# Graph kernel: counting edge chunks node-major, two chunks at a time in three PSUM banks

**Profiler page.** One profiled execution on the slowest core, in us unless ns is written; L12 is line 12 of the kernel. 1 busy time (PEld: TensorE's weight loads), 2 busy tenths in 40 slices (PEclk: granted clock), 3 DMA queues, 4 the chain that ended last, 5 costly groups with the idle time before them and its releaser, 6 DMA issues.

```text
span 1522.1 us, 36514 instructions
## 1 busy us (share of the span) xinstructions
PE 1258.1 (83%) x12042; PEld 1104.7 (73%) x12042; DVE 845.9 (56%) x3005; ACT 669.8 (44%) x1849; POOL 1112.7 (73%) x1150
## 2 busy tenths in 40 slices
PE   2456898999989899998589888888888389998997
PEld 2245887898888798887578788878887256676675
DVE  3985454567655575565255455545544335665565
ACT  2866665666667657665144225423431011121121
POOL 7667777777777777776677777777777757777773
PEclk9956999999999999898799999999999679898897
DMA  3232555456655545657678868877875624354432
GB/s 103 81 91 64 160 169 166 117 151 190 175 166 159 155 132 168 185 169 195 197 191 223 229 183 222 239 217 187 233 206 131 162 60 103 97 125 116 116 92 64
DMA packets 248262, 235.43 MB, mean 155 GB/s; under 512 B 137443, under 2 KB 207512, under 8 KB 247173
## 3 DMA queue, kind: packets, MB, share of 16 engines
q1 hardware_dynamic: 206853, 148.54, 34.9%
q0 software_dynamic: 41216, 84.48, 21.3%
HBM read 173.22 MB, written 59.68 MB: 153 GB/s over the span
## 4 chain that ended last, share of the span: by engine, by line
PE 59%; POOL 13%; issue 12%; DVE 6%; DMA 5%; ACT 3%; ACTq 1%; SPq 1%; DVEq 0%; POOLq 0%
PE ps_product L2077 26%; POOL ring_parts L1029 13%; PE ps_banks L2011 7%; PE ps_banks L2034 7%; PE ps_pack L2051 7%; PE ps_banks L2015 2%; PE ps_banks L2039 2%; DMA ring_parts<-node_table,packed_src 2%; ACT adjacency L1188 1%; ACT packed_T L1231 1%; DMA src_raw<-in_src_dram 1%; PE ps_banks L2120 1%; PE ps_pack L2059 1%; PE ps_banks L2216 1%; DMA ring_parts<-node_table,src_idx 1%
## 5 line engine op out<-in xcount | busy, mean ns | idle before, releaser
L1029 POOL DMA_INDIRECT ring_parts<-node_table,src_idx x880 | 854.2, 971 | 293.2 <-issue 277.5
L2077 PE MATMUL ps_product<-adjacency,table_parts 128*128 128x232 bf16 x4116 | 497.4, 269 | 11.7 <-DVE acc L1604 11.7
L2077 PEld LDWEIGHTS ps_product<-adjacency,table_parts 128*128 128x128 bf16 x4116 | 396.8, 102 | 24.7 <-DVE acc L1604 12.9
L1188 ACT CAST adjacency<-ps_banks 128x550 f32 x448 | 299.1, 668 | 223.4 <-PE ps_banks L2039 187.5
L1231 ACT COPY packed_T<-ps_pack 67x64 f32 x832 | 174.0, 209 | 279.9 <-PE ps_pack L2051 173.7
L1029 POOL DMA_INDIRECT ring_parts<-node_table,packed_src x216 | 205.5, 952 | 79.6 <-issue 64.3
L2034 PE MATMUL ps_banks<-code_onehot,lo_onehot 128*128 128x300 bf16 x896 | 200.9, 310 | 25.8 <-ACT adjacency L1188 22.6
L2011 PE MATMUL ps_banks<-onehot,ring_parts 128*128 128x64 f32 x992 | 145.9, 296 | 38.3 <-issue 33.4
L2011 PEld LDWEIGHTS ps_banks<-onehot,ring_parts 128*128 128x128 f32 x992 | 136.1, 213 | 46.3 <-issue 45.5
L1569 DVE TENSOR_TENSOR acc<-acc,ps_banks 128x64 f32 x220 | 48.6, 221 | 215.7 <-PE ps_banks L2011 107.6
L1578 DVE TENSOR_SCALAR code_onehot<-code_iota,code_T 128x600 bf16<-128x600 bf16 x448 | 160.9, 383 | 0.3 <-issue 0.2
(11 more groups left out here) (281 smaller groups left out, 1492.6 us busy)
## 6 DMA issues: line engine op xcount, KB each, us to landing
kept_tiles<-adjacency SPq DMA_DIRECT2D x84, 406.0 KB
adjacency<-kept_tiles SPq DMA_DIRECT2D x84, 406.0 KB
edge_in<-in_edge_attr_dram SPq DMA_DIRECT2D x207, 128.0 KB
ring_parts<-node_table,src_idx POOLq DMA_INDIRECT x880
packed_attr<-packed_T SPq DMA_DIRECT2D x8, 864.0 KB
adjacency<-packed_attr SPq DMA_DIRECT2D x6, 1152.0 KB, 9.6
node_table<-row_space SPq DMA_DIRECT2D x49, 96.0 KB
table_parts<-node_table SPq DMA_DIRECT2D x7, 672.0 KB
```

The lines of the kernel that those rows point to most:

```text
L1029: gps.indirect_dma_start(to, None, table[c], bass.IndirectOffsetOnAxis(index, 0)).then_inc(gathered[s], 16)
L1188: nc.scalar.copy(adjacency[:, b, :, bass.ds(at, n)].rearrange("p (t b) n -> p t b n", t=2), chunk_banks(m).rearrange("p t (b n) -> p t b n ...
L2077: product = mm(ps_product[:, 0:COLS], table_parts[:, k, part, :], adjacency[:, buffer_of(c, tile), k, :], start=(k == 0 and part == 0), st ...
```

**Starting point.**

- median of 3 runs: 1525.01 us
- profiled execution: 1523.99 us, span 1522.1 us
- TensorE busy: 1258.1 us (83%), mean granted clock 0.91
- GpSimd busy: 1112.7 us (73%)
- VectorE busy: 845.9 us (56%)
- ScalarE busy: 669.8 us (44%)

**Reference program.**

```python
def _gcn_conv(x, W, b, src, dst, n):
    x = x @ W
    norm = dinv[src_f] * dinv[dst_f]            # from node degrees, with self loops
    msg = x[src_f] * norm[:, None]
    return segment_sum(msg, dst_f, num_segments=n) + b

h = relu(layernorm(x))
x = x + gcn(gcn(h, W1, b1), W2, b2)             # pass 1 and pass 2
h = relu(layernorm(x))
W = (silu(edge_attr @ mlp_w1 + mlp_b1) @ mlp_w2 + mlp_b2) * C[:, None]
agg = segment_sum((h @ lin1_w)[src] * W, dst) / count      # pass 3
x = x + silu(agg @ lin2_w + lin2_b) @ lin_w + lin_b
```

**Modification.** The code of a chunk is laid out with the destination outside and the 50 source blocks inside, so that a chunk's count is 12 columns of 50 in PSUM, each in 64 places, eight to a bank. Two chunks stand in three banks, 23 columns, with their common column once: column 11 takes from both. One pair is five products, cut where a bank ends, in place of four products a chunk (two in the first chunk of a tile). There is one set of three banks where there were two sets of two; TensorE waits for the copies of the pair before, and ScalarE copies both chunks once the pair is counted. Slots hold whole pairs, and the second and third pair come later among the products of the slot. `adjacency` keeps its size.

```diff
-HIGH = 25
+HIGH = 50
+PAIR_COLS = 24
+BANK_COLS = 8
...
     def place_build(plan, number, start, slots):
-        for i, part in enumerate(spread(TILE_CHUNKS, slots)):
-            plan.onehots[start + i] = [(number * TILE_CHUNKS + q, BUILT[number], q) for q in part]
+        for i, part in enumerate(spread(TILE_CHUNKS // 2, slots)):
+            plan.onehots[start + i] = [(number * TILE_CHUNKS + q, BUILT[number], q)
+                                       for pair in part for q in (2 * pair, 2 * pair + 1)]
...
-        def chunk_banks(m):
-
-            return ps_count[:, m % 2 * 2:m % 2 * 2 + 2, 0:HIGH * SPAN]
+        def pair_columns(first, n):
+
+            return ps_banks[:, 0:PAIR_COLS // BANK_COLS, :].rearrange("p t e -> p (t e)").rearrange(
+                "p (c b) -> p c b", c=PAIR_COLS)[:, first:first + n, 0:HIGH]
...
-                act.wait_ge(chunk_counted, m + 1)
+                act.wait_ge(chunk_counted, m - m % 2 + 2)
                 wait(act, chunk_copied, m)
-                nc.scalar.copy(
-                    adjacency[:, b, :, bass.ds(at, n)].rearrange("p (t b) n -> p t b n", t=2),
-                    chunk_banks(m).rearrange("p t (b n) -> p t b n", n=SPAN)[:, :, :, 0:n]
-                ).then_inc(chunk_copied, 1)
+                nc.scalar.copy(adjacency[:, b, :, bass.ds(at, n)],
+                               pair_columns(m % 2 * (SPAN - 1), n).rearrange("p n b -> p b n")
+                               ).then_inc(chunk_copied, 1)
...
-                        for chunk, column in counted[0:1]:
+                        for chunk, column in counted[0:2]:
                             copy_chunk(b, *chunk, column)
                         for q in packs[0:1]:
                             pack_out(q)
-                        for chunk, column in counted[1:2]:
-                            copy_chunk(b, *chunk, column)
                         for chunk, column in counted[2:]:
                             copy_chunk(b, *chunk, column)
...
-            def count_chunk(m, tile, q):
-
-                pe.wait_ge(chunk_onehot, m + 1)
+            def count_pair(m, tile, q):
 
                 def left(n):
                     return lo_onehot[:, n // CHUNKS % LO_SETS, :, n % CHUNKS]
-                wait(pe, chunk_copied, m - 1)
-                for half in range(2):
-                    last = mm(chunk_banks(m)[:, half, :], left(m),
-                              code_onehot[:, m % CODE_SETS, half * HIGH * SPAN:(half + 1) * HIGH * SPAN],
-                              start=True, stop=(q == 0))
-                for half in range(2) if q else ():
-                    shared = code_onehot[:, (m - 1) % CODE_SETS, half * HIGH * SPAN:(half + 1) * HIGH * SPAN]
-                    last = mm(chunk_banks(m)[:, half, :].rearrange("p (b n) -> p b n", n=SPAN)[:, :, 0], left(m - 1),
-                              shared.rearrange("p (b n) -> p b n", n=SPAN)[:, :, SPAN - 1], start=False, stop=True)
-                last.then_inc(chunk_counted, 1)
+
+                def count(n, span, at, start, stop):
+                    code = code_onehot[:, n % CODE_SETS, span[0] * HIGH:span[1] * HIGH]
+                    return mm(pair_columns(at, span[1] - span[0]), left(n),
+                              code.rearrange("p (n b) -> p n b", b=HIGH), start=start, stop=stop,
+                              skip_group_check=True)
+                pe.wait_ge(chunk_onehot, m + 2)
+                wait(pe, chunk_copied, m)
+                cut, own = BANK_COLS, SPAN - 1
+                count(m, (0, cut), 0, True, q == 0)
+                if q:
+                    count(m - 1, (own, SPAN), 0, False, True)
+                count(m, (cut, SPAN), cut, True, False)
+                count(m + 1, (0, 2 * cut - own), own, False, True)
+                count(m + 1, (2 * cut - own, SPAN), 2 * cut, True, True).then_inc(chunk_counted, 2)
...
                         sum_window(c, n)
                         for chunk in counted[0:1]:
-                            count_chunk(*chunk)
+                            count_pair(*chunk)
                         for q in packs[0:1]:
                             pack(q)
                         for piece in pieces[:third]:
                             multiply(c, *piece)
-                        for chunk in counted[1:2]:
-                            count_chunk(*chunk)
                         for piece in pieces[third:2 * third]:
                             multiply(c, *piece)
-                        for chunk in counted[2:]:
-                            count_chunk(*chunk)
+                        for chunk in counted[1:2]:
+                            count_pair(*chunk)
                         for q in packs[1:]:
                             pack(q)
                         for piece in pieces[2 * third:]:
                             multiply(c, *piece)
+                        for chunk in counted[2:]:
+                            count_pair(*chunk)
```

More of the change, by code:

```diff
@@ L111, in gnn_kernel @@
     QUADS = -(-NB // 4)
-    CODES = 2 * HIGH * SPAN
+    CODES = HIGH * SPAN
     HALF_SPAN = SPAN // 2
@@ L117, in gnn_kernel @@
     assert PG % PIECE == 0 and TILE_STEP * TILES == NG and HALVES[1] * TILE_STEP * CHUNKS <= 512 and PT % CHUNKS == 0 and R == 64 and NT <= 512
-    assert NB <= 2 * HIGH and HIGH * SPAN <= 512 and N - 1 + COLS <= ACC and 2 * P < TAIL < GROUP
+    assert NB <= HIGH and HIGH <= WINDOW and 2 * SPAN - 1 <= PAIR_COLS and TILE_CHUNKS % 2 == 0 and N - 1 + COLS <= ACC and 2 * P < TAIL < GROUP
     def first_group(tile):
@@ L344, in gnn_kernel @@
         early.close()
-        adjacency = sb("adjacency", [P, 2, 2 * HIGH, COLS], BF16)
+        adjacency = sb("adjacency", [P, 2, HIGH, COLS], BF16)
         table_parts = sb("table_parts", [P, NB, 3, F], BF16)
@@ L1167, in clear @@
                 nc.scalar.copy(adjacency[:, b, :, CLEAR:COLS],
-                               zeros[:, 0:COLS - CLEAR].unsqueeze(1).to_broadcast([P, 2 * HIGH, COLS - CLEAR])
+                               zeros[:, 0:COLS - CLEAR].unsqueeze(1).to_broadcast([P, HIGH, COLS - CLEAR])
                                ).then_inc(cleared, 1)
@@ L1500, in _ @@
             code_f = code_T[:].bitcast(F32)
-            link(vec.tensor_scalar(code_f, code_T[:], float(SPAN), float(CODE_ONE), ALU.mult, ALU.add))
+            link(vec.tensor_scalar(code_f, code_T[:], 1.0, float(CODE_ONE), ALU.mult, ALU.add))
             in_tile = inner(place[:, 0:NC])
@@ L1506, in _ @@
             link(vec.tensor_tensor(in_tile, in_tile, shared, ALU.subtract))
-            link(vec.tensor_tensor(tiled(code_f), tiled(code_f), of_tiles(place[:, 0:NC]), ALU.add))
+            link(vec.scalar_tensor_tensor(out=tiled(code_f), in0=of_tiles(place[:, 0:NC]), scalar=float(HIGH),
+                                          in1=tiled(code_f), op0=ALU.mult, op1=ALU.add))
             link(vec.tensor_copy(code_T[:], code_f))
@@ L2158, in fast_path @@
                     for n in range(SLOT_COUNT[c]):
-                        counted = plan.onehots.get(n - 1, [])
+                        counted = plan.onehots.get(n - 1, [])[::2]
                         pieces = plan.products.get(n, [])
```

**Forecast.** GpSimd's gathers were taken to bound the counting passes. Some 95 us of TensorE savings lay nearly all off the path, at most 4.2 us plus one or two at the hand-over counting; forecast no change, 1523.5 us, between 1518 and 1529 us.

**After the run.** About level: a run takes 0.23% more time than it did.

The kernel after takes 1528.97 us in the median (1523.97 to 1534.86, 33 runs), the kernel before 1525.01 us (1520.98 to 1530.55, 33 runs). The ratio is 1.0023, 95% interval 1.0015 to 1.0032: slower by 0.23%, 2 to 5 us.

A forecast was written before the change was run, and what follows sets the result against it.

The forecast's parts named there:

- What bounds the passes: Passes that count chunks: they last as long as GpSimd's gathers, about 1.25 us each, 5.0 us a slot of four.
- the limit beside it: TensorE in the counting passes: looks fuller than it is, idle 38.3 us before the window sums, mostly "issue".
- Some 95 us of TensorE time saved: TensorE's count products: a pair falls from 1.42 us to 0.95 to 1.0 us, over 224 pairs, nearly all off the path.
- TensorE's saving pays for short waits: TensorE's counts: its saved time covers short waits for both copies of the pair before, 2 x 0.67 us.
- ScalarE's work in a slot (3.6 of 5.0 us): ScalarE with about 3.1 chunks a slot: 2.1 + 1.2 + 0.3 us of work fits in the 5.0 us.
- The strongest way to the other side: ScalarE's PSUM copies at stride 64: at 1.1 us each, TensorE waits, rings starve, about 1550 us; chance of slower 0.12.
- The term for the hand-over: Gathers and hand-over at 717 to 731 us: gain of at most 4.2 us of gather waits plus one or two us.
- less TensorE work gains nothing: Counting passes: the removed TensorE work lies nearly all off the path, so no change; chance of same 0.76.

**Why the prediction of no change was wrong.**

The forecast was 1523.5 us, a hair faster, in a range of 1518 to 1529 us. The measured 1528.97 us lies at the very edge of that range: its width held the number, but the mechanism had the sign wrong.

**The main cause.** With one set of three PSUM banks, TensorE waited for both of ScalarE's copies before it could count the next pair: 41.1 us in and around pass 1, where the kernel before, with two sets, had 22.6 us. TensorE's reserve there, the time it is idle because the next gathered group is not there yet, fell from 36.4 to 14.5 us, and its last window sum of pass 1 began 3.9 us later than in the kernel before. The next pass's table was stored later, and GpSimd stood still 18.3 us at the hand-over in place of 14.3 us. The measured loss is 0.23% (0.15 to 0.32%), 1525.01 to 1528.97 us. When only the products into the first bank were let go after the first copy, all else as in the change, the gap was 14.2 us and the kernel took 1525.58 us, the time of the kernel before (1525.67 us beside it). With two sets of two banks and the same node-major layout it took 1524.7 us, and 1524.4 us when the new order of the queues was kept as well.

**What bounds the passes was read rightly, the limit beside it was not.** The prediction took the passes to be bound by gathers at 1.25 us each, and they are: in the kernel after gathers still follow each other at 1.25 us (999.46, 1000.71 and 1001.95 us in pass 2). But it named TensorE's idle time before the window sums (38.3 us) as a sign that TensorE was not full, and did not set the new waits against it: a reserve of some 36 us in 600 us. How narrow it is was shown by the kernel before with one set of banks: 1630.45 us, as each chunk then waited for the copy just before it.

**"Some 95 us of TensorE time saved" was three times too much.** The prediction priced a pair of chunks before at 1.42 us from the busy times of two groups of products (224 ns for each wide one, 130 ns for each narrow one) and a pair after at about 1.0 us. But the profile's length of a product overlaps the start of the next one, and times summed by group count the overlap again. What a chunk or a pair occupies is read from start to start. In the kernel before one chunk goes from 499.71 to 500.05 us, where the next work begins, 0.34 us:

```profile
499.71 0.42 PE L2034 MATMUL ps_banks<-code_onehot,lo_onehot 128*128 128x300 bf16 x2
499.97 0.26 PE L2039 MATMUL ps_banks<-code_onehot,lo_onehot 128*128 128x25 bf16 x2
500.05 0.78 PE L2077 MATMUL ps_product<-adjacency,table_parts 128*128 128x232 bf16 x6
```

and in the kernel after a pair goes from 502.73 to 503.27 us, 0.54 us:

```profile
502.73 0.71 PE L2035 MATMUL ps_banks<-code_onehot,lo_onehot 128*128 128x400 bf16 x5
503.27 1.35 PE L2082 MATMUL ps_product<-adjacency,table_parts 128*128 128x232 bf16 x12
```

That is 0.14 us saved per pair (0.68 to 0.54 us), times 224 is 31 us, and TensorE's busy time fell by 30.3 us. The price before was 1.42 us against 0.68 us. The Trainium skill, "TensorE: Matmul & The Clock Gate", "Step-by-step: what each phase is for", says the same of a stream of products: the drain of one overlaps the fill of the next, so each costs about its columns. The trace agrees for wide products: two of 300 columns took 0.26 us from start to start, and five products with 1,250 columns 0.54 us, 0.43 ns a column in both cases, at a granted clock of 1.00 (2.4 GHz). It does not for narrow ones: two of 25 columns took 0.08 us, 1.6 ns a column.

**"TensorE's saving pays for short waits" is the step that failed.** The prediction held the longer wait for both copies to be paid by the shorter products. Between 75 and 760 us the waits for copies of counts rose by 18.5 us, for packing copies by 13.1 us, for edge fields by 4.2 us, for VectorE's one-hots (a pair needs two) by 7.4 us: 43 us of new waits, against 23.3 us less of busy time in the same stretch (30.3 us in the whole kernel). The kernel with the divided wait had the packing-copy waits too (15.9 us) and lost nothing, so of these terms the wait in front of the counts is the one that is shown to cost time.

The prediction compared ScalarE's work in a slot (3.6 of 5.0 us) with the slot's length. On average ScalarE is indeed not the limit: it was busy for 397 of the 631 us from 100 to 731 us, 3.1 us of each 5.0. But it works in order. In the kernel after the count of a pair began at 717.26 us while ScalarE had four packing copies (from 717.00 us) and an edge field before its two count copies (from 718.47 and 719.31 us), and the next pair could begin only at 720.13 us, after a wait of 1.06 us. No products of a tile stood between those two pairs, as in all the last slots of pass 1; another such wait was 1.56 us.

**The strongest way to the other side was not the one.** The prediction feared copies of 1.1 us from the stride of 64 elements. They took 666 ns, and 668 ns before, so this rival fell with its premise.

**The term for the hand-over had the wrong sign.** The prediction counted up to 4.2 us that gathers waited for TensorE, and one or two us at the hand-over. The 4.2 us held nothing to win: they are 14 waits, none over 0.3 us, which is the fixed gap. The hand-over cost 4.0 us. It was a place where TensorE had just caught up (the last window sum waited 0.28 us for its gather), so a faster TensorE could win little there, and a later one could lose. That less TensorE work gains nothing was forecast rightly: the two kernels with two sets of banks (1524.7 and 1524.4 us) and the one with the divided wait (1525.58 us) are all within 0.1% of the kernel before.

**TensorE's clock does not explain the loss.** Between 75 and 760 us the mean granted clock was 0.90 before and 0.89 after, and the node-major kernel with two sets of banks, at 0.88 there, lost nothing. Between 700 and 725 us, where the delay showed, the granted clock was higher in the kernel after, the late one, than in the kernel before. The busy times by stretch (TensorE, weight loads, VectorE, ScalarE, GpSimd, then clock, DMA share and GB/s), before:

```profile
700.00:725.00 25.00, 18.99 (x135) 16.61 (x135) 15.92 (x62) 10.90 (x35) 12.95 (x14) 0.72 0.84 220
```

and after:

```profile
700.00:725.00 25.00, 20.19 (x176) 17.61 (x173) 15.64 (x58) 15.21 (x49) 13.48 (x14) 0.86 0.91 248
```

The 0.72 and 0.86 are means of time at 2.4 and at 1.2 GHz. In the kernel before the low stretch followed TensorE's 3.33 us of idle time that ended at 701.49 us: the eight products of a window sum took 1.94 us there, and 1.08 us at 719.97 us.

**Where the delay arose, and what stays open.** The delay was brought into the last slots: at the fifth window sum from the end of pass 1 TensorE was 3.75 us later than in the kernel before, and at the last one 3.9 us. When the counts ended five slots earlier the gap at the hand-over shrank to 12.7 us, but the gathers stopped inside the pass for 10.7 us, and the kernel took 1539.5 us. Which of the waits inside the pass a later slot makes good was not told apart, and so no run shows why the loss is 4 us and not more or less. The traces compared are single executions, and the one of the kernel after is 2.7 us faster than its median.

**What to carry to other kernels.**

Before PSUM buffers are traded for fewer or larger products, look at the idle time that TensorE has before the work that releases the bound engine: new waits, beyond the busy time that is saved, are paid from it, and averages of busy time do not show it. Look also at where in the pass it lies: with the same counts packed into fewer slots the kernel after had 20.1 us of it in all and still took 1539.51 us. Price a stream of products by the distance of starts, not by a group's busy time or mean. Where two reads share a set of banks, let the products into each bank wait for the last copy that reads that bank only: here this moved the ratio to the kernel before from 1.0023 to 0.9995 (1528.97 and 1525.58 us). The Trainium skill, "PSUM — Partial Sum Buffer", "Summary: rules for kernel authors", gives the rule that a matmul issued while PSUM is read should target another bank, with the semaphores kept by bank. The divided wait keeps to it, and in this case's trace the waits before counts, for copies and one-hots, were 30.7 us in place of 50.7 us.

**What the runs showed of the hardware that was not expected.**

- A copy of 550 fp32 elements by ScalarE out of PSUM took the same time with a stride of 64 elements (666 ns) as with runs of 11 neighbours (668 ns).
- Near the limit, waits do not add up one to one. The kernel before with one set of banks waited 101 us more for copies (22.6 to 123.7 us), was busy for 35.6 us more with the same products at a lower mean clock (0.91 to 0.897), and lost 105 us once the 36 us in reserve were gone. The kernel after waited 19 us more for copies and lost 4 us. The one with divided waits waited 7 us more in pass 1 and lost nothing that can be measured.
- Two products of 25 columns took 0.08 us from start to start where two of 300 took 0.26 us, both at a granted clock of 1.00, while the profile's groups show them at means of 221 and 310 ns.
